# A descriptor scratch of 32768 instead of 16384 bytes per partition, in an eight-stage transformer kernel

## The edit

The program object is created with a scratch of 32768 bytes per partition for the descriptors of DMAs issued by GpSimd, where it had 16384, the default. All SBUF buffers are placed 16384 bytes higher in each partition. Nothing else in the kernel is edited.

```diff
@@ -3451,7 +3451,7 @@
     import concourse.bacc as bacc
     from concourse.bass_utils import run_bass_kernel_spmd
 
-    nc = bacc.Bacc("TRN2", target_bir_lowering=False, num_devices=1)
+    nc = bacc.Bacc("TRN2", target_bir_lowering=False, num_devices=1, dynamic_dma_scratch_size=32768)
     inputs = {name: np.asarray(a) for name, a in inputs.items()}
     x = inputs["L0_attn_x"].reshape(B, TILES, P, P).transpose(0, 2, 1, 3)
     arrays = {"x_first": np.ascontiguousarray(x)}
```

## The program it belongs to

```python
scores = jnp.einsum('bsr,nr->bsn', Q, K) / math.sqrt(K.shape[1])
topk_scores, topk_idx = jax.lax.top_k(scores, kk)          # kk = 8, 4096 keys
weights = jax.nn.softmax(topk_scores, axis=-1)
selected_V = V[topk_idx]                                   # rows of 128 floats
output = jnp.einsum('bskd,bsk->bsd', selected_V, weights)
...
x = _layernorm(x + _L3_attn_ref(x, ...), axis=-1)
x = _layernorm(x + _L3_ffn_ref(x, ...), axis=-1)
```

## Where the time went without the edit

| what | before |
|---|---|
| time, median of 3 runs | 2144.76 us (2142.37 to 2146.17) |
| time of the profiled execution | 2140.79 us |
| its span in the trace | 2138.9 us |
| TensorE busy | 1891.1 us (88%) |
| VectorE busy | 1565.6 us (73%) |
| ScalarE busy | 1224.6 us (57%) |
| GpSimd busy | 610.5 us (29%) |
| packets of the GpSimd DMA queue | 8192, 16.79 MB |
| first and last gather start at | 1647.0 and 1978.2 us |

### One profiled run, no edit

One profiled execution on the slowest core, in us unless ns is written; L12 is line 12 of the kernel. 1 busy time (PEld: TensorE's weight loads), 2 busy tenths in 40 slices (PEclk: granted clock), 3 DMA queues, 4 the chain that ended last, 5 costly groups with the idle time before them and its releaser, 6 DMA issues. The chain is left out here.

```text
span 2138.9 us, 31989 instructions
## 1 busy us (share of the span) xinstructions
PE 1891.1 (88%) x10615; PEld 1301.7 (61%) x10624; DVE 1565.6 (73%) x3762; ACT 1224.6 (57%) x2527; POOL 610.5 (29%) x802
## 2 busy tenths in 40 slices
PE   7999979999699999389999999999789998983697
PEld 5667644444477777268888888887586444443342
DVE  4555547777358888558999999999513999994498
ACT  3334437666354545168888887887203767763365
POOL 2221226768212222200000000000001777777121
PEclk9999989999699999589999999999857999996799
DMA  2000020000300000000000000000400222222100
GB/s 90 29 29 1 28 87 11 16 6 11 108 1 21 11 16 6 24 1 2 6 16 6 2 16 6 6 2 16 190 1 9 53 56 61 64 66 60 47 26 25
DMA packets 34759, 65.80 MB, mean 31 GB/s; under 512 B 8534, under 2 KB 19806, under 8 KB 33846
## 3 DMA queue, kind: packets, MB, share of 16 engines
q1 hardware_dynamic: 26422, 47.16, 6.4%
q0 software_dynamic: 8192, 16.79, 3.1%
HBM read 51.34 MB, written 12.58 MB: 30 GB/s over the span
## 5 line engine op out<-in xcount | busy, mean ns | idle before, releaser
L2163 DVE SCALAR_TENSOR_TENSOR pk_level<-pk_sums,pk_least 128x1024 f32<-128x1024 f32 x256 | 321.6, 1276 | 22.9 <-ACT pk_sums L2071 21.7
L2071 ACT ACTIVATE pk_sums<-pk_sum 128x512 f32<-128x512 f32 x512 | 278.7, 601 | 94.5 <-PE pk_sum L2290 92.2
L2522 POOL DMA_INDIRECT tk_values<-top_keys_values,tk_index x256 | 242.5, 947 | 205.2 <-DVE tk_index L2683 127.3
L2298 PE MATMUL pk_weights<-product_keys_early_ident,pk_level 128*128 128x128 f32 x2048 | 269.5, 274 | 26.3 <-DVE pk_level L2163 24.3
L2298 PEld LDWEIGHTS pk_weights<-product_keys_early_ident,pk_level 128*128 128x128 f32 x2048 | 225.9, 141 | 53.0 <-DVE pk_level L2163 33.8
L2828 PE MATMUL tk_to_act<-tk_keys,tk_xT 128*128 128x512 f32 x512 | 231.0, 597 | 23.2 <-ACT tk_scores L2596 22.1
L2828 PEld LDWEIGHTS tk_to_act<-tk_keys,tk_xT 128*128 128x128 f32 x512 | 93.3, 190 | 142.8 <-issue 91.4
L1737 PEld LDWEIGHTS er_outs<-experts_early_w,er_hT 128*128 128x128 f32 x1024 | 134.0, 192 | 59.8 <-issue 56.4
L1156 PE MATMUL ml_outs<-experts_early_we,ml_xT 128*128 128x512 f32 x320 | 160.4, 629 | 3.5 <-DVE ml_r L1013 3.5
L2290 PE MATMUL pk_sum<-pk_lay_corners,pk_partsT 96*128 96x256 bf16 x1024 | 154.1, 272 | 0.9 <-ACT pk_sums L2071 0.9
L2681 DVE MAX8 tk_best<-tk_scores 128x8 f32<-128x4096 f32 x32 | 141.1, 4409 | 12.8 <-ACT tk_scores L2596 12.8
(11 more groups left out here) (415 smaller groups left out, 3707.0 us busy)
## 6 DMA issues: line engine op xcount, KB each, us to landing
tk_scores<-top_keys_compress SPq DMA_DIRECT2D x1, 4096.0 KB
tk_values<-top_keys_values,tk_index POOLq DMA_INDIRECT x256, 2.5
att_x_proj<-x_first SPq DMA_DIRECT2D x4, 512.0 KB, 5.2
att_x_res<-x_first SPq DMA_DIRECT2D x4, 512.0 KB, 4.1
x_after_attention<-att_y SPq DMA_DIRECT2D x4, 512.0 KB, 4.8
experts_early_w<-experts_w SPq DMA_DIRECT2D x2, 1024.0 KB
x_after_attention<-ml_y SPq DMA_DIRECT2D x8, 256.0 KB, 2.0
experts_ahead_x<-x_after_attention SPq DMA_DIRECT2D x8, 256.0 KB, 3.3
```

Of the source, the lines that this page charges most:

```text
L2071: act.activation(sums[:, n % SUMS, half * HALF:(half + 1) * HALF], bank[:], ACT.Copy).then_inc(S.free.sem, 1)
L2163: dve.scalar_tensor_tensor(level[:, n % LEVELS, :], sums[:, n % SUMS, :], least[:, t % 2, h:h + 1], sums[:, n % SUMS, :], ALU.is_ge, ALU.m ...
L2298: ins = pe.matmul(weights[:, ch * P:(ch + 1) * P], level[:, n % LEVELS, ch * P:(ch + 1) * P], ident[:], is_transpose=True, start=h == 0 an ...
L2522: pool.indirect_dma_start(out=values[:, slot, k, :], out_offset=None, in_=c["values"], in_offset=bass.IndirectOffsetOnAxis(ap=index[slot][ ...
```

## A guess before measuring

The prediction took GpSimd, at 10.0 us per tile of eight gathers, to pace the top-keys stage by a hair. With the gathers' 320 us unchanged and 0 for addresses, the sum was 0: 2144.8 us, range 2140.5 to 2149.5.

## Measured

About level: a run takes 0.18% more time than it did.

The kernel after takes 2147.87 us (median of 26 runs, 2140.97 to 2151.86), the kernel before 2143.86 us (26 runs, 2137.94 to 2146.80). The ratio is 1.0018 with a 95% interval of 1.0011 to 1.0024, that is 2.4 to 5.1 us slower: small, but clear of zero. The profiled execution after took 2146.26 us, with a span of 2144.4 us.

The account below looks back on a forecast made before the run.

Parts of the forecast that it names:

- the sum: Whole kernel: fixed issue cost of the gathers unchanged and 0 for the moved addresses, together 0 us of change.
- a gather's wait for room: Top-keys stage: a gather waiting for descriptor space; judged absent, since the gap is 0.30 us even with the scratch empty.
- the price of an address: All other buffers: a possible cost of their moved addresses; put at 0, as sizes, order and relative distances stay.
- the gap of 0.30 us is a fixed cost of issuing: Top-keys gathers: the gap is constant from the first gather, so twice the scratch leaves 256 x 1.25 = 320 us.
- GpSimd paces this stage by a hair: Top-keys stage: eight gathers take GpSimd 10.0 us per tile, while VectorE comes round every 9.85 us.
- put 0 on the addresses: All other buffers: they move but keep sizes, order and relative distances, so their new addresses cost 0.
- The slow side: Top-keys gathers: larger scratch lengthens each gap by a quarter, 256 x 0.075 = 19 us, to 2164 us; slower by over 0.2%: 0.07.

## Review

### Why the prediction was right in size and wrong in its reason

**What was forecast.** No change, 2144.8 us with 2140.5 to 2149.5, and 0.86 on a move of less than 0.2%. The time came out at 2147.87 us, inside the range, and the ratio of 1.0018 lies just inside 0.2%, with an interval (1.0011 to 1.0024) that reaches over it. But the sum was 0, and the kernel is slower by 2.4 to 5.1 us beyond doubt. That the forecast held is luck of size: the stage with the gathers alone grew by 5.5 us, and 2144.8 + 5.5 = 2150.3 us would have been outside the range.

**The main cause.** GpSimd's drain at the end of the top-keys stage grew from 5.56 to 9.48 us and held the barrier 3.92 us longer, because the descriptors of more gathers were still held when it came. The drain is the instruction with which GpSimd arrives at the barrier. The price is about 0.082 us for each held gather: the drain takes 0.30 us when another drain has just gone before, 5.56 us when only 64 gathers are issued, 9.48 us when 112 are, with either scratch. With all 256 gathers it takes 9.48 us with the larger scratch, as long as 112 gathers do, and 5.56 us with the default, as long as 64 do. That 112 and 64 are what is held in these two kernels is read from those equal lengths; the trace has no count of it. With the 9.48 us moved by an added drain to where GpSimd idles, the stretch from the first gather to the barrier lost 3.2 of the 5.5 us that it had gained. The time was then 2143.84 us beside 2143.70 us of the kernel before, ratio 1.0008 (0.9999 to 1.0016), which fits but overlaps with the 1.0018 of the change alone.

**The step that failed: that without an added instruction the cost can only be a gather's wait for room or the price of an address.** There was a third place for a price: an instruction that was there all along and, by its length, works off what the scratch has kept. I read only the gathers and VectorE's instructions beside them. The drains are not counted as busy, and the page, its 40 slices and its costliest groups don't show them; in the view of the barrier's line the 5.56 us before stood beside 3.77 us of TensorE's weight load, 1.67 of ScalarE, 0.12 of VectorE and 0.01 of SyncE, and GpSimd was the last to arrive, by 1.4 us. Whoever asks what a larger scratch changes should ask who empties it.

**The step that the gap of 0.30 us is a fixed cost of issuing, which another scratch leaves alone: right for 255 gathers, wrong for one.** It rested on the first 39 gathers of the default scratch. The other 217 would not have changed it: along the whole stream before, each gap is about 0.30 us, or 0.51 us behind a group of small operations. But with the larger scratch the gap before the 201st gather is 2.30 us instead of 0.51, in both profiles with that scratch and all 256 gathers; with 8192 bytes six gaps are about 0.3 us longer; with the default, and with up to 112 gathers, none is. So something besides the fixed issue cost does depend on the scratch. I take it for the release of old descriptors on the way, but that wasn't shown.

**The step that GpSimd paces this stage by a hair: right, and by more than a hair.** The prediction set 10.0 us per tile for eight gathers against VectorE's 9.85 and left out the groups of small operations in GpSimd's own queue. With them four tiles take 42.0 us, 10.5 us each, and the stream takes 331.2 us and not the 320 us of the prediction. In the kernel before, VectorE has the last tile's places ready at 1942.22 + 4.42 = 1946.64 us, and GpSimd comes to its first gather for that tile 22.8 us later (timelines of VectorE and GpSimd):

```profile
1942.22 4.42 DVE L2683 FIND_INDEX8 tk_index<-tk_best,tk_scores 128x8 uint32<-128x4096 f32 x1
1969.43 0.95 POOL L2522 DMA_INDIRECT tk_values<-top_keys_values,tk_index  x1 [0.30 <-issue]
```

For the first tile that distance is 0.9 us. So a delay of GpSimd finds no slack behind it: of the 1.79 us of the long gap 1.5 us were still there at the last gather.

**The step that put 0 on the addresses: right.** A pad of 16384 bytes under all buffers, with the default scratch, took 2142.95 us beside 2143.70 us, ratio 0.9996 (0.9987 to 1.0004).

**The slow side, as forecast.** It was a longer gap at every gather (19 us). No such thing came; the added cost stands in two places, one drain and one gap.

**What the sum would have been.** 3.9 for the drain and 1.5 for the gap make 5.5 us with 0.1 us of rest; the timed difference is 4.0 us (2.4 to 5.1). In the profiled pair the last stretch was 2.4 us shorter, at a granted clock of 0.94 beside 0.92, and the stretch ahead of the gathers 2.4 us longer. Whether the later barrier regularly gives something back through the clock stays open.

**How much the scratch may hold.** By 0.082 us each, the drain stands for 112 gathers with the default when 112 are issued, and (4.902 - 0.303)/0.082 = 56 with 8192 bytes. The Trainium skill, "DMA: Bandwidth & Descriptors", section "SWDGE vs HWDGE vs iDMA", has GpSimd append the descriptors to rings in a reserved part of SBUF; its section "Terms" gives 16 bytes for one, and "The descriptor swizzle" 9 read and 9 write descriptors for each of 16 engines in a transfer of 1 MiB to 128 partitions. If a ring has as many bytes as the scratch has in one partition, and a gather here needs as many descriptors, an estimate from these figures is 16384/16/9 = 113 gathers for the default, 56 for 8192 bytes and 227 for 32768. The drain with 8192 bytes fits the second. The first is not contradicted, and not tested either: 112 gathers were held with the default, and no run issued 113. The third no run shows; with 256 gathers and 32768 bytes the drain is that of 112.

**What stays open.** Why 256 gathers leave 64 held with the default and 112 with twice the scratch. The default can hold 112 as well, so the 3.92 us come from how much is held when this stage ends, and not from the size as such; with another number of gathers the sign could be the other, which no run tried. What happens in the single gap of 2.30 us wasn't tested.

### What to carry to other kernels

After DMAs issued from GpSimd, look at GpSimd's drain at the next barrier (the view of the barrier's line, not the page): here it cost 0.30 us plus 0.082 us for each gather still held, as read from its length; it was on the path, and waiting didn't shrink it. A drain put where GpSimd idled took the 9.48 us over whole, and 3.2 us came off the stage. More descriptor memory brought no gain here, where the gaps showed no wait for room, and more was left for that drain. A cost that is constant in the trace at one size of a resource isn't thereby independent of the size: here no gap stood out at 16384 bytes, one did at 32768 and six at 8192.

### What the runs showed of the hardware that I had not expected

- The length of the drain repeats to a nanosecond or two across executions and kernels: 5556, 5557 and 5557 ns; 9477, 9477, 9477 and 9476 ns.
- Time alone didn't shorten the drain: with 64 gathers, the last started 238 us before, it took 5.56 us, in line with all 64 being still held.
- Half the default scratch (8192 bytes) shortened the drain by only 0.65 us and lengthened each of six gaps by 0.3 us; the default was the fastest of the three sizes by the stretch that holds the gathers: 349.4, 348.3 and 353.8 us for 8192, 16384 and 32768 bytes, one profile each.
